# A CIN recommendation tower: the block products over quarters instead of halves of TensorE's rows

**Trace summary.** How to read it: one execution, slowest core, us unless ns; L and a number is a source line. 1 busy time by engine, 2 the same in 40 slices (tenths; PEclk the granted TensorE clock), 3 DMA queues, 4 the chain that set the end, 5 groups by cost and what they waited for, 6 DMA issues and landing times.

```text
span 1263.1 us, 20895 instructions
## 1 busy us (share of the span) xinstructions
PE 1232.6 (98%) x5536; PEld 947.2 (75%) x5536; DVE 1021.1 (81%) x2975; ACT 883.1 (70%) x2837; POOL 996.5 (79%) x843
## 2 busy tenths in 40 slices
PE   2999999999999999999999999999999999999999
PEld 1776777777778777777777777777778877787777
DVE  4888788888875888989883898888886689878973
ACT  4666777777756777777873778777774777758872
POOL 7878898888875889988884898888886688856640
PEclk9999999999999999999999999999999999999999
DMA  6423632233330233332221332222233022331000
GB/s 181 92 69 87 155 69 58 64 72 72 72 72 3 72 72 73 72 72 69 57 50 42 72 70 60 45 57 64 69 72 72 16 63 68 72 70 55 4 1 1
DMA packets 130303, 81.37 MB, mean 64 GB/s; under 512 B 91255, under 2 KB 98935, under 8 KB 130056
## 3 DMA queue, kind: packets, MB, share of 16 engines
q1 hardware_dynamic: 119794, 77.27, 25.2%
q0 software_dynamic: 10240, 2.64, 2.3%
q10 hardware_dynamic: 150, 0.12, 0.0%
HBM read 73.42 MB, written 3.94 MB: 61 GB/s over the span
## 4 chain that ended last, share of the span: by engine, by line
PE 92%; DVE 2%; POOL 2%; issue 1%; DMA 1%; ACT 1%; ACTq 0%; SPq 0%; DVEq 0%; POOLq 0%
PE y_dve L590 12%; PE y_act L590 11%; PE y_dve L591 11%; PE y_dve L592 11%; PE y_act L591 11%; PE y_act L592 11%; PE x_ps L569 11%; PE g_ps L634 6%; PE g_ps L620 2%; POOL sums L520 1%; DVE acc L919 1%; PE f_ps L620 1%; PE x_ps L564 1%; PE x_ps L565 1%; PE x_ps L566 1%
## 5 line engine op out<-in xcount | busy, mean ns | idle before, releaser
L751 ACT ACTIVATE scaled<-y_act,ec 128x128 f32<-128x128 f32 x2556 | 724.1, 386 | 310.3 <-PE y_act L592 309.1
L919 DVE SCALAR_TENSOR_TENSOR acc<-y_dve,ec,acc 128x128 f32<-128x128 f32 x2052 | 567.1, 345 | 124.9 <-PE y_dve L592 124.7
L520 POOL TENSOR_TENSOR sums<-sums,scaled 128x512 f32<-128x512 f32 x383 | 518.6, 1354 | 84.7 <-ACT scaled L751 57.1
L480 POOL DMA_INDIRECT e<-in_table,ids_all x320 | 307.4, 961 | 58.2 <-issue 23.7
L590 PE MATMUL y_dve<-k1h,x1h 128*128 128x512 f32 x641 | 295.6, 461 | 1.2 <-DVE x1l L884 1.0
L590 PE MATMUL y_act<-k1h,x1h 128*128 128x512 f32 x639 | 281.7, 441 | 1.4 <-issue 0.8
L591 PE MATMUL y_dve<-k1l,x1h 128*128 128x512 f32 x641 | 250.7, 391 | 0.0
L592 PE MATMUL y_dve<-k1h,x1l 128*128 128x512 f32 x641 | 250.0, 390 | 0.0
L591 PE MATMUL y_act<-k1l,x1h 128*128 128x512 f32 x639 | 249.8, 391 | 0.0
L592 PE MATMUL y_act<-k1h,x1l 128*128 128x512 f32 x639 | 249.2, 390 | 0.0
L520 POOL TENSOR_TENSOR sums<-scaled 128x512 f32<-128x512 f32 x128 | 166.7, 1302 | 77.8 <-ACT scaled L751 73.0
(11 more groups left out here) (144 smaller groups left out, 872.6 us busy)
## 6 DMA issues: line engine op xcount, KB each, us to landing
rotated<-e_rows SPq DMA_DIRECT2D x93, 560.0 KB
rotated<-e_rows SPq DMA_DIRECT2D x93, 80.0 KB
e<-in_table,ids_all POOLq DMA_INDIRECT x320, 6.5
ebd<-ec SPq DMA_DIRECT2D x256, 10.0 KB
G<-in_k_t SPq DMA_DIRECT2D x5, 512.0 KB, 5.7
k<-in_k_t SPq DMA_DIRECT2D x1, 2560.0 KB, 16.4
e_rows<-e SPq DMA_DIRECT2D x31, 80.0 KB, 2.4
e_rows<-e SPq DMA_DIRECT2D x31, 40.0 KB, 2.5
```

Of the source, the lines that this page charges most:

```text
L480: pool.indirect_dma_start(e[n % 3][:, g * D:(g + 1) * D], None, table, bass.IndirectOffsetOnAxis(ap=ids_all[:, n, g:g + 1], axis=0))\
L520: nc.gpsimd.tensor_tensor(into, first, scaled[:, i % RING, :], ALU.add).then_inc(sum_step, 1)
L751: ins = nc.scalar.activation(scaled[:, i % RING, k * P:(k + 1) * P], y_act[i % YA][:, k * P:(k + 1) * P], ACT.Copy, scale=ec[n % 4][:, j, ...
L919: nc.vector.scalar_tensor_tensor(out=into, in0=made, scalar=ec[n % 4][:, j, m:m + 1], in1=into if c else seed, op0=ALU.mult, op1=ALU.add). ...
```

**Timings so far.**

| | before |
|---|---|
| median of 3 runs | 1265.22 us |
| profiled execution | 1264.83 us, span 1263.1 us |
| PE busy (matmuls) | 1232.6 us, 98% |
| PEld busy (weight loads, beside PE) | 947.2 us, 75% |
| DVE busy | 1021.1 us, 81% |
| ACT busy | 883.1 us, 70% |
| POOL busy | 996.5 us, 79% |
| chain that ended last | PE 92%, DVE 2%, POOL 2%, ACT 1%, DMA 1% |
| `gram` matmuls, L620, in that chain | g_ps 2%, f_ps 1% |
| granted TensorE clock | full in all 40 slices |

**Reference program.**

```python
e = jnp.stack([tbl_m[ids[:, m]] for m in range(40)], axis=1)     # 1024 samples x 40 fields x 16
x = e
for k in (k0, k1, k2):                                           # 128x40x40, then 128x128x40 twice
    x = jnp.einsum('bhd,bmd,ohm->bod', x, e, k)
    outputs.append(jnp.sum(x, axis=-1))
z = jnp.concatenate(outputs, axis=1)                             # 1024 x 384
h = jnp.concatenate([z, dense_ctx], axis=1)
h = jnp.maximum(h @ W_top1 + b_top1, 0.0)
h = jnp.maximum(h @ W_top2 + b_top2, 0.0)
y = h @ W_top3
```

**Change tried.** A gram is cut into quarters of 32 rows and 2 samples. Its 8 matmuls of 64 rows x 164 columns become 16 of 32 rows x 82 columns, each with a weight load of its own (all 128 columns of `x2`, in its 32 rows). Quarters 0 and 1 share bank g for blocks 0 to 2, quarters 2 and 3 share bank x1, and all four take turns in bank f for block 3. Where a quarter takes over a bank from another, TensorE waits on a semaphore until the other's last matmul into that bank is done: `f_quarter_done` three times in a gram, `first_quarter_done` twice. The layout of the banks and what reads them are as before.

```diff
-GRAM_STEPS = [(0, 3, "f", 0), (1, 0, "x1", 0), (0, 0, "g", 0), (1, 1, "x1", 1), (0, 1, "g", 1), (1, 2, "x1", 2),
-              (0, 2, "g", 2), (1, 3, "f", 1)]
+QUARTERS, QR, QS = 4, P // 4, BB // 4
+
+
+GRAM_STEPS = [(1, 3, "f", 1, 0, 0), (0, 0, "g", 0, 0, 0), (2, 0, "x1", 0, 0, 0), (0, 1, "g", 2, 0, 0), (2, 1, "x1", 2, 0, 0),
+              (0, 2, "g", 4, 0, 0), (2, 2, "x1", 4, 0, 0), (3, 3, "f", 3, 1, 0),
+              (1, 0, "g", 1, 0, 1), (3, 0, "x1", 1, 0, 2), (0, 3, "f", 0, 2, 0), (1, 1, "g", 3, 0, 0), (3, 1, "x1", 3, 0, 0),
+              (1, 2, "g", 5, 0, 0), (3, 2, "x1", 5, 0, 0), (2, 3, "f", 2, 3, 0)]
...
-                for half, j, name, k in GRAM_STEPS:
+                for quarter, j, name, k, f_quarters, first_quarters in GRAM_STEPS:
                     b = GB * n + j
-                    if (name, half) == ("f", 1):
-                        pe.wait_ge(f_lower_done, n + 1)
-                    rows, samples = slice(half * HALF, (half + 1) * HALF), slice(half * HB, (half + 1) * HB)
-                    ins = nc.tensor.matmul(gram_banks[name][:, k * HB * M1:(k + 1) * HB * M1], x2[b % (2 * GB)][rows, :],
+                    if f_quarters:
+                        pe.wait_ge(f_quarter_done, 3 * n + f_quarters)
+                    if first_quarters:
+                        pe.wait_ge(first_quarter_done, 2 * n + first_quarters)
+                    rows, samples = slice(quarter * QR, (quarter + 1) * QR), slice(quarter * QS, (quarter + 1) * QS)
+                    ins = nc.tensor.matmul(gram_banks[name][:, k * QS * M1:(k + 1) * QS * M1], x2[b % (2 * GB)][rows, :],
                                            ebd[b // JB % 2][rows, b % JB, samples, :].rearrange("p b m -> p (b m)"),
                                            start=True, stop=True)
-                    if (name, half) == ("f", 0):
-                        ins.then_inc(f_lower_done, 1)
+                    if name == "f" and quarter != 2:
+                        ins.then_inc(f_quarter_done, 1)
+                    elif (quarter, j) in ((0, 2), (2, 2)):
+                        ins.then_inc(first_quarter_done, 1)
                 ins.then_inc(g_done, 1)
```

More of the change, by code:

```diff
@@ L304, in cin_tower @@
         g_done, z3_done, mlp_done = sem("g_done"), sem("z3_done"), sem("mlp_done")
-        f_lower_done = sem("f_lower_done")
+        f_quarter_done, first_quarter_done = sem("f_quarter_done"), sem("first_quarter_done")
         k1h_ready, k1_copied, first_copied, ec_ready, x1h_ready = (
```

**Forecast.** TensorE, busy 98% of the span, sets the time; a gram takes 0.73 + 0.16 + 0.73 + 0.1 = 1.72 us, 0.40 us more, and 32 grams add 12.8 us, to 1278 us; predicted 1277 us, range 1262 to 1287.

**Outcome.** The kernel now needs 1.8% more time.

The kernel takes 1287.88 us (median of 4 runs, 1286.50 to 1288.09) against 1265.34 us before in the same comparison: a ratio of 1.0175, 95% interval 1.0163 to 1.0187, so 22.5 us slower. The forecast was 1277 us, between 1262 and 1287.

A forecast was written before the change was run, and what follows sets the result against it.

The forecast's parts named there:

- The step of a pass: In a gram's quarter, a weight load holds its rows for 0.11 us, so passes step at 0.11 us, not 0.07.
- pitch of 0.145 us: Before the change, a gram's halves run side by side at 0.145 us a pass of 164 columns, paced by the stream.
- Two stages instead of one: Banks g and x1 pass between quarters: two stages of six passes, each first load, five 0.11 steps, 0.07 stream: 0.73 us.
- The drain: Between a gram's two stages the last matmul must be done: 0.16 us, from a 0.30 us row with a stream near 0.14.
- the way from the last pass to the next layer-2 product: At a gram's end, a last stream of 0.07 us, then 0.1 us to the next layer-2 product.

**Why the forecast was right about the side and too low in its sum.**

**The main cause.** Cutting the gram from halves to quarters made it 0.60 us longer, 32 times, because four quarters share three PSUM banks: the banks' turns put two stages and a drain one behind the other, and each step in a stage costs a full weight load of 0.11 us. With the turns taken away (three quarters, one bank each, the second owners' products left out) a gram took 1.05 us and the kernel 1260.4 us, below the 1265.5 us of the kernel before; with them it took 1.92 us and 1287.9 us. So quarters with a bank each gain about 0.27 us inside a gram, shown for three of the four, and the turns, with the second stage that they force, cost about 0.87.

**The step of a pass: right.** The forecast said that a pass of half the columns would step at the pace of its weight load, 0.11 us, and not at that of its stream, 0.07. The trace after shows 0.11. (Its pitch of 0.145 us for a pass of 164 columns was read from a row of one half to a row of the other; within a half the step is 0.14, which changes nothing in the sum.) With 64-row halves and 82-column passes, and no turn more than before, the kernel took 1286.1 us, as slow as the change itself; with half of the weight columns and the same passes the loads came 0.06 us apart, the step fell to 0.07 us, and the kernel took 1266.9 us. The Trainium skill, "TensorE: Matmul & The Clock Gate", section "LDWEIGHTS (loading the stationary operand)", says that a load's time goes by its columns, not by its rows, at columns / 1.2 ns. Worked out from that figure, an estimate for 128 columns is 107 ns; the steps of 0.11 us agree, with 32 rows as with 64.

**Two stages instead of one: right.** The forecast said that banks g and x1, each filled by one quarter after another, make two stages. The trace has them: twelve steps on the path where a half had eight. The Trainium skill, "TensorEngine Tiling (Array Packing)", "Gotcha 1: PSUM Pressure", says that different row tiles can't access one bank at the same time and that software must keep them apart, which is what the semaphores do here; no run tried it without them.

**The drain: mis-sized.** The forecast took 0.07 us of stream and 0.16 us of drain, 0.23 us from the last pass of a stage to the next owner's start. It measured 0.32 us for bank g: the matmul row lasts 0.27 us (its end is modelled by the profiler) and the next owner starts 0.05 us behind it. For bank x1 it was 0.37 us. One drain put into the kernel before cost 0.33 us a gram and made it 1276.8 us.

**The turns of bank f: left out of the sum.** The forecast counted the two stages of banks g and x1 and put bank f's turns at nothing. Bank f has four owners in a row, and their chain ends last: in the profiled gram they start at 650.81, 651.31, 651.85 and 652.35, and the next layer-2 product at 652.73. Writing bank f from one quarter, so that only the turns of the other two banks stay, shortened the gram to 1.83 us, by 0.09 us, and the kernel to 1286.2 us (with the clock full throughout 1283.9 us, where the change took 1286.5 us). It is no more because the two chains run beside each other and are nearly as long; taking one away leaves the other.

**The way in: left out.** Between the last layer-2 matmul and the next one, a gram behind the 40-row transposes costs 0.69 us beside its own time, where it mostly cost 0.62; a gram with no transposes ahead costs 0.32 to 0.33 us in both kernels. So 0.07 us comes with going from the transposes to quarters. It isn't the 32 rows as such: the run of 64-row, 82-column passes has 0.62 us with all weight columns and 0.69 us with half of them. The Trainium skill, "TensorEngine Tiling (Array Packing)", "Key Properties", says that changing the tiling mode drains TensorE; the 0.07 us fits that, but no run shows a drain there by itself.

**The clock: not foreseen, and small.** Once in the profiled run the granted clock fell to half for some 3 us; that cost 1.6 us (the next but one section). Three of the four executions had a mean clock of 0.999 and took 1287.9 to 1288.1 us; the fourth, at 1.000, took 1286.5 us.

The step that failed is thus the sum of a gram, with its drain mis-sized and bank f's turns and the way in put at nothing: 0.40 us more was forecast. With 0.09 for the drain, 0.10 for bank f's last turn (its last pass starts at 652.53, bank x1's at 652.43) and 0.07 for the way in it is 0.66 us; 32 x 0.66 + 1.6 = 22.7 us, against 22.5 measured. That it closes so well is partly luck, as smaller misses cancel: from its first load to the start of its last pass a stage took 0.62 us, twice, where the forecast has 0.66, while bank x1's hand-over took 0.05 us more than bank g's and the way from the last pass to the next layer-2 product 0.20 us, not 0.17.

**What to carry to other kernels.**

Before a matmul is cut into narrower or shorter pieces, compare the stream of one piece with its weight load: where the load is longer, more cutting only adds loads, and the step here stayed at 0.11 us whether 32 or 64 rows were loaded. Count the PSUM banks against the row tiles that should run at a time; a bank that changes its owner inside the group costs a whole drain (0.32 to 0.37 us here), and two chains of turns hide each other, so that taking one away shows little. And when a path is rebuilt, sum every chain of waits to its end and not only the longest by count.

**What the runs showed of the hardware that was not expected.**

TensorE's granted clock fell behind short gaps in a gram. In the kernel after, one gram came behind a wait for VectorE; rows of PE's timeline, with the idle time in brackets:

```profile
1115.01 0.30 PE L626 MATMUL f_ps<-ebd,x 32*128 32x82 f32 x1 [1.01 <-DVE z L903]
...
1116.93 0.75 PE L594 MATMUL y_dve<-k1h,x1h 128*128 128x512 f32 x1
...
1120.45 0.39 PE L596 MATMUL y_dve<-k1h,x1l 128*128 128x512 f32 x1
```

Busy time by stretch, with the granted clock as the third number from the end:

```profile
1114.00:1116.00 2.00, 0.96 (x18) 0.83 (x17) 1.79 (x6) 0.81 (x4) 1.71 (x3) 1.00 0.00 0
1116.00:1118.00 2.00, 2.00 (x19) 1.73 (x20) 0.00 (x0) 0.87 (x2) 1.98 (x2) 0.75 0.05 4
1118.00:1120.00 2.00, 2.00 (x6) 1.56 (x5) 1.12 (x4) 0.14 (x1) 1.22 (x2) 0.50 0.00 0
```

After 1.01 us of waiting and a gram of 1.92 us the clock stood at 0.50, which is 1.2 of 2.4 GHz, and eight layer-2 steps took 3.52 us where they take 1.94 us at the full clock: 1.6 us. Before, the same gram had a wait of 1.03 us ahead of it and the clock stayed full:

```profile
1096.78 0.37 PE L620 MATMUL f_ps<-ebd,x 64*128 64x164 f32 x1 [1.03 <-DVE z L895]
```

Nor do that wait and a long gram bring it down by themselves: with 82-column passes in halves, a wait of 1.04 us and a gram of 1.95 us, with no hand-over more than the kernel before has, left the clock full in the profiled execution.

In the run with bank f's turns alone (banks g and x1 written by one quarter each, ten matmuls a gram), the grams hold two waits of TensorE's weight loads each (19.0 us in 64 waits), and the clock fell to 0.50 eleven times. The next gram then came 37.46 us after the last one instead of 35.88: eleven times 1.58 us, 17 us of the 45 us that the profiled execution (1310.4 us) lay above the kernel before. So where the clock fell, it cost 1.58 us behind the gram, more than the 0.80 us by which the gram itself was longer than before (2.12 against 1.32 us). In the profiled run of quarters without turns, whose grams have no such waits, it never fell; that the waits are what brings it down is inferred from this comparison, not tried by itself.
